# Loads of layers 0 and 3 issued a stage sooner, and the last residual stored by quarters

### What is the reference?

```python
x = L0_attn_x                                    # (1, 2048, 128)
xn = _layernorm(x, axis=-1)
s = _L0_attn_ref(xn, w_q, w_kv, w_out)           # 16 heads of 64, causal, rotary tables
g = _silu(_L0_ffn_ref(xn, w_gate, w_up, w_down)) # int32 weights * 1/127, silu(gate) * up, down
x = x + s * g
...                                              # layers 1 and 2
xn = _layernorm(x, axis=-1)
s = _L3_attn_ref(xn, ...)                        # 16 heads of 64
g = _silu(_L3_ffn_ref(xn, ...))                  # soft mixture of experts
x = x + s * g
return x

def _L3_attn_ref(...):                           # its tail
    h = att @ Wo + bo + x
    y = _ln(h, lnm_s, lnm_b)
    m = jax.nn.gelu(y @ W1 + b1) @ W2 + b2
    return m + h
```

### What was edited?

Layer 0's FFN weights are loaded during the norm stage before it, the masks and rotary tables during the FFN stage, and the weights of layer 3's last part during the mixing stage of the expert branch. The waits for them move to those stages' ends. The residual stage of layer 3 goes away: its multiply and add for each quarter follow the last addition of that quarter, and the sync engine stores each quarter (256 KB) when it is ready. The last stage ends in a barrier behind the stores.

```diff
+class QuantizedWeights:
+    H = 384
+    ...
+    def ahead(self, dve, pool, sp):
+        loaded = self.core.sems("f0_loaded")
+        load = Loads(sp.e, loaded)
+        load(self.raw[0][:, :], self.io["L0_ffn_w_gate"])
+        load(self.raw[1][:, :], self.io["L0_ffn_w_up"])
+        load(self.raw[2][:, :].rearrange("p (j d) -> p j d", j=3), self.io["L0_ffn_w_down"].rearrange("(j p) d -> p j d", p=P))
+        sp.wait_ge(loaded, load.n)
...
-def quantized_ffn(core, io):
+def quantized_ffn(core, weights, tables):
...
         def vector(dve):
-            dve.wait_ge(loaded, 48)
             for i in range(3):
...
-        sync(sp)
+        tables.load(sp)
...
+class RotaryTables:
...
+    def load(self, sp):
         loaded = self.core.sems("tables_loaded")
         load = Loads(sp.e, loaded)
         load(self.maskq[:, :], self.io["mask_q"].bitcast(BF16))
...
         load(self.cosT[:, :], self.io["rope_cos"])
         load(self.sinT[:, :], self.io["rope_sin"])
         sp.wait_ge(loaded, load.n)
...
 def attention3
...
-            mlp.load(sp)
             norm.moments(dve, lambda i: core.XN[:, i, :], 1e-5)
...
 class NormedMlp, begin
-        pool.wait_ge(self.loaded, self.total)
         pool.e.memset(self.ones[:, :], 1.0).then_inc(scaled, 1)
...
 class NormedMlp
+    def sync(self, sp):
+        for c in range(4):
+            s = slice(4 * c, 4 * c + 4)
+            sp.wait_ge(self.done, c + 1)
+            sp.e.dma_start(self.out[:, s, :], self.core.X[:, s, :]).then_inc(self.stored, 16)
+        sp.wait_ge(self.stored, 64)
...
 class NormedMlp, vector
-            dve.e.tensor_tensor(H[:, 4 * c:4 * c + 4, :], H[:, 4 * c:4 * c + 4, :], y, ALU.add).then_inc(self.added, 1)
+            s = slice(4 * c, 4 * c + 4)
+            dve.e.tensor_tensor(H[:, s, :], H[:, s, :], y, ALU.add).then_inc(self.added, 1)
+            dve.wait_ge(self.added, c + 1)
+            dve.e.tensor_tensor(core.GATE[:, s, :], core.GATE[:, s, :], H[:, s, :], ALU.mult).then_inc(self.product, 1)
+            dve.wait_ge(self.product, c + 1)
+            dve.e.tensor_tensor(core.X[:, s, :], core.X[:, s, :], core.GATE[:, s, :], ALU.add).then_inc(self.done, 1)
...
 class SoftMoe, mix
         vector(dve)
+        load(sp)
         core.end()
...
 def program
-        norm_layer(core, 0)
-        quantized_ffn(core, io)
         with ExitStack() as own:
-            RotaryAttention(core, own, io).run()
+            tables = RotaryTables(core, own, io)
+            with ExitStack() as inner:
+                weights = QuantizedWeights(core, inner, io)
+                norm_layer(core, 0, weights.ahead)
+                quantized_ffn(core, weights, tables)
+            RotaryAttention(core, own, io, tables).run()
...
-                moe.run()
-            attention3(core, kept, io, gains, last)
-        residual(core)
-        stored = core.sems("stored")
-        nc.sync.dma_start(out.rearrange("a (t p) d -> p (a t) d", p=P), core.X[:, :, :]).then_inc(stored, 16)
-        nc.sync.wait_ge(stored, 16)
+                moe.run(mlp.load)
+            attention3(core, io, mlp, last)
```

More of the change, by code:

```diff
@@ L214, in quarters, with __init__ @@
         dve.e.tensor_tensor(core.X[:, s, :], core.X[:, s, :], core.GATE[:, s, :], ALU.add).then_inc(added, 1)
[L217 to L221, removed]
-def quantized_ffn(core, io):
+class QuantizedWeights:
+    H = 384
+    def __init__(self, core, ctx, io):
+        self.core, self.io = core, io
+        self.raw = [ctx.enter_context(core.nc.sbuf_tensor(f"F0_raw{i}", [P, self.H], I32)) for i in range(3)]
+    def ahead(self, dve, pool, sp):
[6 more added lines that the diff above has]
+def quantized_ffn(core, weights, tables):
     nc = core.nc
@@ L227, in quantized_ffn @@
         sb = lambda n, s, d=F32: ctx.enter_context(nc.sbuf_tensor("F0_" + n, s, d))
-        H = 384
-        raw = [sb(f"raw{i}", [P, H], I32) for i in range(3)]
+        H, raw = weights.H, weights.raw
         w = [sb(f"w{i}", [P, H]) for i in range(3)]
@@ L232, in quantized_ffn @@
         h = sb("h", [P, 2, 3, BANK])
[L233 to L241, removed]
+        dequantized, two_made, silu_made, up_made, down_made, gate_made = core.sems(
+            "dequantized", "two_made", "silu_made", "up_made", "down_made", "gate_made")
         def tensor(pe):
@@ L1044, in shift_act @@
         act.e.activation(self.QM[:, m:m + BANK], self.ybanked(it), ACT.Copy).then_inc(self.y_act, 1)
-class RotaryAttention(WideAttention):
-    APART = True
+class RotaryTables:
     def __init__(self, core, ctx, io):
[L1053 to L1062, removed]
+        self.core, self.io = core, io
+        sb = lambda n, s, d=F32: ctx.enter_context(core.nc.sbuf_tensor("L0_" + n, s, d))
+        self.maskq, self.maskk = sb("maskq", [P, P], BF16), sb("maskk", [P, P], BF16)
+        self.cosT, self.sinT = sb("cos", [P, T]), sb("sin", [P, T])
+    def load(self, sp):
         loaded = self.core.sems("tables_loaded")
@@ L1069, in once_more, with __init__ @@
         sp.wait_ge(loaded, load.n)
+class RotaryAttention(WideAttention):
+    APART = True
+    def __init__(self, core, ctx, io, tables):
+        super().__init__(core, ctx, "L0", 16, 64, causal=True, scale=64 ** -0.5)
+        self.io = io
+        self.maskq, self.maskk, self.cosT, self.sinT = tables.maskq, tables.maskk, tables.cosT, tables.sinT
+        self.w = [[self.sb(f"w{d}{x}", [P, P]) for x in "kq"] for d in range(2)]
+        self.Wv = [self.sb(f"Wv{d}", [P, P]) for d in range(2)]
+        self.turned = [self.sb(f"turned{i}", [P, BANK]) for i in range(2)]
+        self.st = [self.sb(f"st{i}", [P, BANK]) for i in range(4)]
     def load(self, load, side, g):
@@ L2331, in attention2, with attention3 @@
         core.end()
-def attention3(core, ctx, io, gains, last):
-    nc = core.nc
-    mlp = NormedMlp(core, ctx, io, gains)
+def attention3(core, io, mlp, last):
+    nc, gains = core.nc, mlp.gains
     with ExitStack() as own:
@@ L2360, with __init__ @@
 class NormedMlp:
-    def __init__(self, core, ctx, io, gains):
+    def __init__(self, core, ctx, io, gains, out):
         self.core, self.nc, self.io, self.gains = core, core.nc, io, gains
+        self.out = out.rearrange("a (t p) d -> p (a t) d", p=P)
         st = lambda n, s, d=F32: ctx.enter_context(core.nc.sbuf_tensor("A3m_" + n, s, d))
@@ L2373, in load @@
         io = self.io
-        self.loaded = self.core.sems("mlp_loaded")
-        load = Loads(sp.e, self.loaded)
+        loaded = self.core.sems("mlp_loaded")
+        load = Loads(sp.e, loaded)
         load(self.rows[:, 0, :], io["L3_attn_bo"].partition_broadcast(P))
@@ L2383, in load @@
         load(self.Wo[:, :, :], io["L3_attn_Wo"].rearrange("(g p) d -> p g d", p=P))
-        sp.wait_ge(self.loaded, load.n)
-        self.total = load.n
+        sp.wait_ge(loaded, load.n)
     def begin(self, pe, act, pool):
@@ L2411, in run @@
             self.norm, self.turn = Norm(core, own, "A3o"), Turn(core, "A3o")
-            self.z_made, self.b2_added, self.up_made, self.gelu_made, self.down_made, self.added = core.sems(
-                "z_made", "b2_added", "up_made", "gelu_made", "down_made", "added")
+            self.z_made, self.b2_added, self.up_made, self.gelu_made, self.down_made, self.added, self.product, self.done, self.stored = core.sems(
+                "z_made", "b2_added", "up_made", "gelu_made", "down_made", "added", "product", "done", "stored")
             pe, dve, act, pool, sp = core.engines()
@@ L2417, in run @@
             self.vector(dve)
+            self.sync(sp)
             core.end()
+    def sync(self, sp):
[4 more added lines that the diff above has]
+        sp.wait_ge(self.stored, 64)
     def bank(self, c, j):
@@ L2483, in __init__, with run @@
         self.hid, self.proc = sb("hid", [P, NS, BANK]), sb("proc", [P, NS, D])
-    def run(self):
+    def run(self, load):
         self.inputs()
-        self.mix()
+        self.mix(load)
     def rms(self, dve, act, src, dst, gain, n, which):
@@ L2539, in inputs, with mix @@
         core.end()
-    def mix(self):
+    def mix(self, load):
         core, xr, xrT, seT, NS = self.core, self.xr, self.xrT, self.seT, self.NS
@@ L2703, in program @@
             last = [kept.enter_context(nc.sbuf_tensor("last" + x, [P, 2, P], BF16)) for x in "qk"]
+            mlp = NormedMlp(core, kept, io, gains, out)
             with ExitStack() as own:
```

### What did one profiled run look like?

One profiled execution on the slowest core, in us unless ns is written; L12 is line 12 of the kernel. 1 busy time (PEld: TensorE's weight loads), 2 busy tenths in 40 slices (PEclk: granted clock), 3 DMA queues, 4 the chain that ended last, 5 costly groups with the idle time before them and its releaser, 6 DMA issues. The chain is left out here.

```text
span 5070.6 us, 68550 instructions
## 1 busy us (share of the span) xinstructions
PE 4485.3 (88%) x27236; PEld 2191.8 (43%) x27236; DVE 3162.5 (62%) x4184; ACT 2503.9 (49%) x3838; POOL 2307.9 (46%) x1315
## 2 busy tenths in 40 slices
PE   5999999996886878877789999996799999999997
PEld 3444444444564333333322223223455555555554
DVE  4657575736665777763377777746565665565564
ACT  2344444446664455552256666663254444445443
POOL 0455555467772478790100000000266666666673
PEclk8999999998998899998889999997899999999998
DMA  1000000002110000000000000000000000000000
GB/s 33 3 3 3 3 3 3 3 1 59 31 33 17 2 2 2 1 1 24 3 2 1 2 2 1 1 1 9 12 1 3 3 1 3 3 3 1 3 1 9
DMA packets 61953, 36.80 MB, mean 7 GB/s; under 512 B 36308, under 2 KB 53888, under 8 KB 61376
## 3 DMA queue, kind: packets, MB, share of 16 engines
q1 hardware_dynamic: 61632, 32.41, 2.5%
HBM read 22.03 MB, written 1.05 MB: 5 GB/s over the span
## 5 line engine op out<-in xcount | busy, mean ns | idle before, releaser
L795 DVE TENSOR_REDUCE L_part<-banks 128x2 f32<-128x1024 f32 (+2 forms) x1600 | 1881.4, 1189 | 967.5 <-PE banks L646 827.5
L780 ACT ACTIVATE L_weights<-banks 128x1024 f32<-128x1024 f32 (+1 forms) x1600 | 1580.6, 1000 | 1060.2 <-PE banks L678 822.8
L704 PE MATMUL banks<-L_weights,L_V 128*32 128x512 f32 (+3 forms) x6400 | 1494.7, 605 | 2.1 <-ACT L_raw L729 1.1
L1002 POOL TENSOR_TENSOR L_wsum<-L_wsum,L_weights 128x1024 f32<-128x1024 f32 (+3 forms) x436 | 966.7, 2217 | 53.9 <-ACT L_weights L780 1.7
L985 POOL TENSOR_TENSOR L_wsum<-L_wsum,L_two 128x1024 f32<-128x1024 f32 x246 | 590.7, 2401 | 854.4 <-DVE L_two L969 850.9
L2392 POOL MEMSET A3m_ones<- 128x128 f32 x1 | 0.3, 280 | 1067.6 <-DMA A3m_Wo<-L_attn_Wo 1067.6
L704 PEld LDWEIGHTS banks<-L_weights,L_V 128*64 128x64 f32 (+1 forms) x6400 | 283.5, 123 | 452.2 <-issue 398.0
L678 PE MATMUL banks<-L_QH,L_KH 64*128 64x512 f32 (+3 forms) x1664 | 432.4, 454 | 18.3 <-issue 10.2
L646 PE MATMUL banks<-L_KH,L_QH 64*128 64x512 f32 (+3 forms) x1664 | 371.6, 428 | 31.2 <-ACT L_weights L780 17.8
L969 DVE TENSOR_TENSOR L_two<-L_weights 128x1024 f32<-128x1024 f32 x246 | 342.7, 1393 | 52.8 <-ACT L_weights L780 34.0
L678 PE MATMUL banks<-L_QL,L_KH 64*128 64x512 f32 (+3 forms) x1664 | 372.2, 382 | 0.0
(11 more groups left out here) (434 smaller groups left out, 5843.4 us busy)
## 6 DMA issues: line engine op xcount, KB each, us to landing
F_early<-F_V SPq DMA_DIRECT2D x63, 128.0 KB, 2.3
F_tab<-xpos SPq DMA_DIRECT2D x8, 512.0 KB, 4.2
F_h<-L_ffn_h_w SPq DMA_DIRECT2D x2, 1024.0 KB, 8.5
F_wqkv<-L_ffn_wqkv SPq DMA_DIRECT2D x2, 768.0 KB
L_cos<-rope_cos SPq DMA_DIRECT2D x1, 1024.0 KB, 5.3
L_sin<-rope_sin SPq DMA_DIRECT2D x1, 1024.0 KB, 7.3
out<-X SPq DMA_DIRECT2D x1, 1024.0 KB, 6.4
F_z<-F_x SPq DMA_DIRECT2D x32, 31.8 KB
```

Source lines behind the costliest of these rows:

```text
L704: mm = pe.e.matmul(O[r, c:BANK], self.V[g % 2][:, kt, h, :], self.W[x % self.NW][:, y, c:BANK], start=kt < starts, stop=kt >= tiles - starts)
L780: act.e.activation(self.W[x % self.NW][:, :, c:BANK], self.banks(it)[:, :, c:BANK], ACT.Exp, scale=self.scale).then_inc(self.exped, 1)
L795: dve.e.tensor_reduce(self.part[n % 3][:, pr, j, p, :], self.banks(it)[:, :, 0:wide], AX.X, ALU.max).then_inc(self.mx_read, 1)
L1002: pool.e.tensor_tensor(acc[:, :, c:BANK], acc[:, :, c:BANK], W[:, :, c:BANK], ALU.add).then_inc(self.summed, 1)
```

### What were the times without the change?

| what | value |
| --- | --- |
| median of 3 runs | 5075.38 us (5074.39 to 5076.9) |
| profiled execution | 5071.85 us |
| its span in the trace | 5070.6 us |
| TensorE busy | 4485.3 us, 88% of the span |
| VectorE busy | 3162.5 us, 62% |
| ScalarE busy | 2503.9 us, 49% |
| GpSimd busy | 2307.9 us, 46% |
| mean granted TensorE clock | 0.945 of full speed |
| store of X, 1024 KB, issue to landing | 6.4 us |
| table L_sin, 1024 KB, issue to landing | 7.3 us |
| a load of 256 KB (F_se), issue to landing | 2.8 us |
| `rows` of layer 0's norm (16 TENSOR_SCALAR, L159) | 4.19 us |
| the same 16 in the norm of layer 3's attention | 5.77 us |
| norm stage of layer 0, start to first FFN issue | 8.16 to 20.24 us |

### What happened to the run time?

Run time stayed within half a per cent, down by 0.43%.

The changed kernel took 5050.9 us (median of 5, 5048.7 to 5055.23) against 5074.39 us for the kernel before, measured beside it (median of 5, 5065.46 to 5076.9). The ratio is 0.9957, with a 95% interval of 0.9942 to 0.9971: 23.5 us less by the medians, 15 to 29 by the interval. Each trace covers one execution; the span fell from 5070.6 to 5047.8 us, by 22.8.

What follows compares the result with a forecast made beforehand. Most of the span is attention limited by TensorE, left alone; four barrier-closed stretches save 4.7 + 6.4 + 1.6 + 8.0 = 20.7 us, taking 5075.4 to 5054.7 us. Predicted 5054.5 us, range 5048 to 5061.

Steps and rivals of the forecast that it cites:

- those four places: Four short stretches, each closed by a barrier, where the engine ending last decides; savings of 4.7, 6.4, 1.6 and 8.0 us.
- Layer 0's FFN weights: Layer 0's FFN stage: weights loaded during the 12 us norm stage are there at once, about 4.7 us go.
- The rotary tables: Stage loading the tables: no work after 68.96 us, next load at 75.75; allowing 0.4 us for the barrier, 6.4 go.
- GpSimd's scaling of Wo against VectorE's rows: Layer 3's norm: with weights present, GpSimd scales earlier, under the statistics; rows take 4.19 not 5.77 us, 1.6 go.
- The end: Tail: store starts 5.0 us sooner, smaller last store saves 3.6, new barrier costs about 0.6; net 8.0 us.
- TensorE's shorter idle time: Layer 0's FFN stage: TensorE also starts after less idle time with the weights early; nothing counted for it.
- The strongest way to the other side: Long attention stages: shifted granted clock, half a per cent more of 4485 us, returns 22 us, leaving 5077; slower 0.02.

### Why was the prediction right, and where a term was off?

The measured 5050.9 us lies inside the predicted 5048 to 5061, 3.6 us below the 5054.5 named as likeliest. The main cause of the gain is what the prediction said: transfers and a small stage of their own stood on the ends of stages that a barrier closes, with all engines idle, and each was taken off. In the two traces those four places give 20.2 of the 22.8 us by which the span fell, against 20.7 forecast; in a second trace of the changed kernel they give 19.0. With the three early loads alone the kernel was 11.4 us faster than before (interval 8 to 18); with the rotary tables alone put back, the changed kernel lost 7.15 us. That the sum of the four came out within 0.5 us of the forecast is in part luck: the first term was too large by 1 us, the last too small by 0.5, and the last hangs on how long one old store took.

- Layer 0's FFN weights, forecast 4.7 us. The wait fell from 4.73 to 0.46 us, but from the start to the stage's last gate only 3.69 us were gained. The term was oversized by about 1 us: 0.46 us of wait stayed, the stage opened 0.40 us later (mostly because the last transposes of the norm stage ahead were slower), and from the first product to the last gate it took 0.18 us more. The prediction counted nothing for TensorE's shorter idle time, and that was too favourable. TensorE began its products warm, after 2.4 us of idle time in place of 6.7, and then fell to the lower clock while working (the first two pairs took 1.34 + 1.91 us; at the higher level a pair takes 1.02). In a second trace of the same code the first pairs took 2.08, 1.91 and 1.91 us, the products 1.3 us more than in the kernel before, and the whole term was 2.53 us.
- The rotary tables, forecast 6.4 us: 6.45 measured, and 6.05 with the tables alone put back. The prediction took the stage's end from VectorE's last instruction and 0.4 us for the barrier; the next load now comes 0.33 us after it.
- GpSimd's scaling of Wo against VectorE's rows, forecast 1.6 us: 1.54 measured. With the weights early but GpSimd's start held until four rows were done, one row took 2059 ns in place of 336 and the gain was lost again, so it is this collision and not the transfer. The term stopped at the next barrier, and there it was too small: the first stage of the attention's heads behind it took about 1 us more and the second 1.6 us less in all five traces without the collision, through the granted clock (0.76 between 3665 and 3672 us, inside the second stage, in the kernel before; 1.00 at that place in the changed one). Followed up to the third head stage the term is 2.0 to 2.5 us.
- The end, from the last addition to SACC to the end of the span, forecast 8.0 us: 8.52 measured (13.66 to 5.14), and 8.50 with the new end alone on the kernel before. Both are against one trace whose old store landed in 6.4 us. With the old end behind the three early loads the store landed in 5.1 us and the end took 12.3 us, and against that the new end gains 7.1; the forecast had taken its 6.4 us from the one trace that it had. The store's start came 5.0 us earlier, exactly as summed; the last store of 256 KB landed in 2.3 us, where 2.8 had been borrowed from a load of that size. With one store of 1024 KB behind the merged residual the end took 7.89 us, against 5.14 with four stores: the early start and the small last store both count. By times alone the new end is not shown: 5.1 us less by the medians, interval from 8.6 less to 1 more.
- The Trainium skill, in "DMA: Bandwidth & Descriptors", section "Anatomy of one DMA", gives 2.0 us plus bytes over 436 GB/s, for transfers issued by GpSimd. By it an estimate for 256 KB is 2.6 us and for 1024 KB 4.4 us. These stores, issued by the sync engine, took 2.3 us and 5.1 to 6.4: the small one is below the rule and the large one above it, and the measurements decide.
- The strongest way to the other side was that the shifted start would change the granted clock in the long attention stages and return 22 us. It did not: the mean clock went from 0.945 to 0.947, and the long stretches between the four places together moved by 0.9 us, in the kernel's favour. Smaller shifts of this kind are real, as the head stages of layer 3 show.
- What the sum left out is the spread of code that the change does not touch. The 2.6 us beyond the four places are 1.73 us of one product group at 2.4 in place of 1.2 GHz and 0.9 us in the long stretches, 0.4 of them in the first two head stages of layer 3. In a second comparison the same pair of kernels differed by 19.4 us by the medians, not 23.5. The traces give the change 17.6 to 20.2 us at its four places, by which trace of the changed kernel and which old store (5.1 or 6.4 us) is taken; whether anything of the rest up to 23.5 us is its own is not settled by these runs. The intervals of both comparisons hold 20.

### What carries over to other kernels?

At a barrier, look for the engine queue that arrives last: if it is one that only waits for a transfer, the transfer can be issued a stage sooner and most of its exposed time goes (here 6.4 of 6.8 us for the tables, but 2.5 to 3.7 of 4.7 us for the FFN's weights, as the products behind them then ran slower), as long as the buffer is free and the stage ahead is longer than the transfer. A final store is worth cutting so that only its last part follows the last result. Look also at what a load's arrival sets free: an engine that starts earlier may move off, or onto, another engine's instructions, and that can shift the granted clock in the stages behind as well.

Before a gain of a few tenths of a per cent is read from total times, compare the traces by landmarks. Here code that was the same in all eight traces took 3351 to 3360 us, so a kernel that had lost 6.1 us at one place could show a span of 5048.7 us, within 1 us of the best.

### What did the runs show of the hardware?

- TensorE's clock rose at three different places in the same sequence of instructions. After an idle time of 10 us at the granted clock 0.50, the stretch from the last norm's statistics to the last addition, 30.5 to 34.3 us, had none, one or two groups of products at the lower level; such a group takes 1.7 to 1.8 us more, and the stretch was 1.7 to 2.1 us longer for each. The Trainium skill, in "TensorE: Matmul & The Clock Gate", Part 1, says that the clock has only two levels, half and full; the group durations of 3.78 against 1.98 and 2.05 us agree.
- A store of the same 1024 KB landed in 6.4 us in one trace and 5.1 us in two others, with nothing else in flight. No run here says why.
- A GpSimd instruction of 1.89 us held exactly one VectorE instruction of sixteen, for 1.7 us beyond its 336 ns, and left the others as they were. The same instruction beside the sixteen statistics held none of them: they took 3.19 us with it and without it.
- A norm stage that ends 1.5 to 1.7 us sooner moved the places at which the granted clock was low in the two head stages behind it, the same way in all eight traces: 51.0 to 51.1 and 191.0 us in three of them, 51.9 to 52.2 and 189.4 in five.
